# Turning the rounded input on VectorE and placing it by small SBUF transfers, in a feed-forward stage bound by TensorE

**Profiler page.** How to read it: one execution, slowest core, us unless ns; L and a number is a source line. 1 busy time by engine, 2 the same in 40 slices (tenths; PEclk the granted TensorE clock), 3 DMA queues, 4 the chain that set the end, 5 groups by cost and what they waited for, 6 DMA issues and landing times.

```text
span 2100.3 us, 40839 instructions; the slowest of 8 cores (2088.4 to 2100.3 us)
## 1 busy us (share of the span) xinstructions
PE 1993.5 (95%) x13106; PEld 1061.9 (51%) x13106; DVE 1634.0 (78%) x2504; ACT 1292.1 (62%) x2054; POOL 400.7 (19%) x555
## 2 busy tenths in 40 slices
PE   3699999999999999999998899999999999999998
PEld 2355555645555555565555544444444444444553
DVE  3257767677888889999987788878787878787875
ACT  1566776756766766665667776655566565555551
POOL 1112222122323222322321100111101111111112
PEclk9999999999999999999999999999999999999999
DMA  9966666566767665655637211211122221111122
GB/s 181 167 136 168 163 151 169 153 175 160 201 188 204 183 210 170 188 172 164 186 108 215 61 36 36 66 42 39 47 51 51 47 55 38 40 45 41 41 61 70
DMA packets 119151, 245.66 MB, mean 117 GB/s; under 512 B 43275, under 2 KB 57867, under 8 KB 118431
## 3 DMA queue, kind: packets, MB, share of 16 engines
q1 hardware_dynamic: 100527, 193.26, 30.5%
q0 software_dynamic: 18416, 49.81, 15.0%
HBM read 201.60 MB, written 50.34 MB: 120 GB/s over the span
## 4 chain that ended last, share of the span: by engine, by line
PE 80%; issue 7%; DMA 4%; DVE 4%; ACT 3%; DVEq 2%; POOL 1%; SPq 0%; ACTq 0%; POOLq 0%
PE PS L730 21%; PE PS L990 20%; PE PS L866 18%; PE PS L836 10%; PE PS L722 4%; PE PS L821 2%; DMA WBIG<-wo 2%; PE PS L773 1%; DMA WST<-w1t 1%; PE PS L779 1%; PE PS L751 1%; PE PS L791 1%; PE PS L849 1%; DMA XL<-x 1%; ACT QKS L1170 0%
## 5 line engine op out<-in xcount | busy, mean ns | idle before, releaser
L730 PE MATMUL PS<-WBIG,XT 128*128 128x512 bf16 x2560 | 609.3, 382 | 23.0 <-DMA WBIG<-wv 10.9
L730 PEld LDWEIGHTS PS<-WBIG,XT 128*128 128x128 bf16 x2560 | 245.5, 99 | 283.1 <-issue 35.0
L990 PE MATMUL PS<-WBIG 128*128 128x512 fp8e4 x1536 | 360.7, 379 | 7.6 <-DVE WBIG L1703 7.6
L866 PE MATMUL PS<-WST,WBIG 128*128 128x512 bf16 (+2 forms) x1280 | 249.3, 339 | 9.9 <-DVE RP L1522 5.1
L836 PE MATMUL PS<-WBIG,OGT 128*128 128x512 bf16 x1024 | 244.4, 382 | 9.6 <-ACT OSQ L1059 6.6
L990 PEld LDWEIGHTS PS<-WBIG 128*128 128x128 bf16 x1536 | 149.6, 98 | 185.8 <-issue 11.6
L866 PE MATMUL PS<-XL,WBIG 128*128 128x512 bf16 x1024 | 239.6, 379 | 0.4 <-DVE RP L1522 0.3
L1170 ACT ACTIVATE QKS<-PS,CB,CW 128x510 f32<-128x510 f32 (+2 forms) x192 | 140.3, 731 | 126.8 <-PE PS L866 124.7
L1513 DVE SCALAR_TENSOR_TENSOR QKS<-PS,CW,QKS 128x510 f32<-128x510 f32 (+2 forms) x192 | 131.8, 686 | 91.7 <-ACT QKS L1170 91.3
L866 PEld LDWEIGHTS PS<-WST,WBIG 128*128 128x128 fp8e4 x1280 | 123.8, 98 | 117.4 <-issue 15.3
L1046 ACT ACTIVATE GS<-PS 128x512 bf16<-128x512 f32 x124 | 74.1, 598 | 144.8 <-PE PS L730 143.2
(11 more groups left out here) (149 smaller groups left out, 3246.8 us busy)
## 6 DMA issues: line engine op xcount, KB each, us to landing
WST<-w1t SPq DMA_DIRECT2D x64, 512.0 KB, 6.0
WST<-w2t SPq DMA_DIRECT2D x64, 512.0 KB, 5.0
XL<-x SPq DMA_DIRECT2D x32, 512.0 KB, 8.4
X<-x POOLq DMA_DIRECT2D x32, 512.0 KB, 6.5
x1s<-X SPq DMA_DIRECT2D x32, 512.0 KB, 3.3
CTB<-tq SPq DMA_DIRECT2D x31, 512.0 KB, 4.5
CTB<-tk SPq DMA_DIRECT2D x30, 512.0 KB, 5.8
xqs<-XQ SPq DMA_DIRECT2D x32, 256.0 KB, 2.1
```

The source lines that it names most:

```text
L730: mm = t.matmul(bank(n % 2), XT[:, (b % 2) * D + c * 128: (b % 2) * D + (c + 1) * 128], W[:, c * wm + off:c * wm + off + 512], start=(c == ...
L866: mm = t.matmul(hbank(st)[:, 0:n2], W1F[:, c * 4096 + k * 128: c * 4096 + (k + 1) * 128], xqf(w, c, 0, n2), start=(c == 0), stop=(c == 7))
L990: mm = t.matmul(obank(o)[0:m, hf * 512:(hf + 1) * 512], yblk(w, j, c, 1)[:, 0, :], W2F[:, c * 1024 + hf * 512: c * 1024 + (hf + 1) * 512], ...
```

**Timings so far.**

| what | before |
|---|---|
| time, median of 3 (us) | 2102.29 (2095.87 to 2102.98) |
| the profiled execution's own time (us) | 2101.84 |
| its span, slowest core (us) | 2100.3 (cores 2088.4 to 2100.3) |
| granted TensorE clock, all cores | 0.990 to 0.993 |
| TensorE matmul busy | 1993.5 us, 95% |
| VectorE busy | 1634.0 us, 78% |
| ScalarE busy | 1292.1 us, 62% |

**Computes.**

```python
# x: (8, 4096, 1024); one sequence per core
x = x + layernorm(attention(layernorm(x)))
x = x + layernorm(ffn(layernorm(x)))

def bit_linear(x, w):           # x rounded to 8 bits a row, w to -1, 0, 1
    return einsum('bsd,hd->bsh', act_quant(x), weight_quant(w))

def ffn(x):                     # D = 1024, hidden = 4096
    h = bit_linear(x, w1)
    h = depthwise_conv1d(h, conv_w, conv_b)   # 3 taps along the sequence
    return bit_linear(silu(h), w2)
```

**Modification.** The blocks of sets 2 to 8 are no longer turned by TensorE. VectorE's transpose turns each 32x32 square of a loaded block within itself (`XSv`, two buffers in the space of attention tiles that are no longer used), and SyncE then issues sixteen SBUF-to-SBUF transfers that put the squares in their places: each moves 32 partitions x 8 pieces x 32 bf16 values, in runs of 64 bytes. ScalarE's copy out of PSUM goes away for these blocks. The steps at which the blocks are turned move from 8, 15, 22 and 29 of a set's 32 to 5, 11, 17 and 23. The first hidden group of a set waits for the transfers. Sets 0 and 1 keep the TensorE transposes.

```diff
+    XSv = (KT[:], SBB[:])
...
-            at_x[32 * (w - 1) + 7 * j + 8] = b
+            at_x[32 * (w - 1) + 6 * j + 5] = b
...
# SyncE
         def load_xq(b):
             w, j, m = xblk[b]
             r0 = t0s[w] + 128 * j
-            if b >= 2:
+            if b >= XB0 + 2:
+                s.wait_ge(v_xt, b - XB0 - 1)
+            elif b >= 2:
                 s.wait_ge(t_xq, b - 1)
...
+        def place_xq(b):
+            w, j, m = xblk[b]
+            s.wait_ge(v_xt, b - XB0 + 1)
+            s.wait_ge(t_h, 32 * (w - 1))
+            dst = XQFv[w % 2].rearrange("p (c n) -> p c n", c=8)
+            src = XSv[b % 2].rearrange("p (c e n) -> p c e n", c=8, e=4)
+            for a in range(4):
+                for e in range(4):
+                    col = 128 * j + 32 * a
+                    s.dma_start(out=dst[32 * e:32 * e + 32, :, col:col + 32],
+                                in_=src[32 * a:32 * a + 32, :, e, :]
+                                ).then_inc(d_xs[b % 4], 16)
...
             if st - 2 in at_x and at_x[st - 2] + 2 < NXB:
                 load_xq(at_x[st - 2] + 2)
+            if st - 1 in at_x:
+                place_xq(at_x[st - 1])
...
# TensorE
-            if k == 0:
+            if k == 0 and w < 2:
                 t.wait_ge(a_xq, xb_of[(w, nxb_w[w] - 1)] + 1)
+            elif k == 0:
+                for j in range(nxb_w[w]):
+                    b = xb_of[(w, j)]
+                    t.wait_ge(d_xs[b % 4], 256 * xs_no(b))
...
-            if st in at_x:
-                turn_xq(at_x[st])
...
# ScalarE
-            if st in at_x:
-                xq_out(at_x[st])
...
# VectorE
             if main:
                 conv_b(st)
+            if st in at_x:
+                b = at_x[st]
+                v.wait_ge(d_xl[b % 2], 16 * (b // 2 + 1))
+                if b - 2 >= XB0:
+                    v.wait_ge(d_xs[(b - 2) % 4], 256 * xs_no(b - 2))
+                v.transpose(XSv[b % 2], XQTv[b % 2]).then_inc(v_xt, 1)
```

More of the change, by code:

```diff
@@ L206, in build_program @@
     a_qs = sem("a_qs")
+    v_xt = sem("v_xt")
+    d_xs = [sem("d_xs0"), sem("d_xs1"), sem("d_xs2"), sem("d_xs3")]
     v_l4, p_l4e, p_l4p, p_l4r, p_l4 = (sem("v_l4"), sem("p_l4e"), sem("p_l4p"),
@@ L316, in build_program @@
         if w >= 2:
-            at_x[32 * (w - 1) + 7 * j + 8] = b
+            at_x[32 * (w - 1) + 6 * j + 5] = b
+    XB0 = min(at_x.values())
     at_grp, at_slice, at_ln4, at_last = {}, {}, {}, {}
@@ L356, in build_program @@
     for st in range(F1, S_END):
-        if st in at_x:
-            b7.append(("x", at_x[st]))
         if st % 32 == RM_AT and 1 <= st // 32 <= NW:
@@ L363, in build_program, with xs_no @@
     b7_before = {b: a for a, b in zip(b7, b7[1:])}
+    def xs_no(b):
+        return len([x for x in range(XB0, b + 1) if x % 4 == b % 4])
     def hbank(st):
```

**Outcome.** About level: a run takes 0.34% less time than it did.

The changed kernel takes 2091.26 us (median of 14 runs, lowest 2088.62), the one before 2097.18 us (14 runs, lowest 2094.92). The ratio is 0.9966, with a 95% interval of 0.9959 to 0.9974: it is faster by 0.34%, some 7.1 us (5.5 to 8.6). The two medians are over all 14 runs and lie 5.9 us apart; the ratio and its interval leave out the slow runs, in which the cores of one die had a lower granted clock. The profiled execution has a span of 2089.4 us on its slowest core (2079.1 to 2089.4 over the cores).

What follows compares the result with a forecast made beforehand. The prediction took TensorE as the limit in the feed-forward main loop: 2102.3 us, less 11.4 for removed transposes, plus 2 for new VectorE stalls, with transfers fitting, gives 2093 us, range 2085 to 2107.

Steps and rivals of the forecast that it cites:

- The most likely class: Whole kernel: a time within 0.5% of the one before, given 0.47, against 0.37 for faster and 0.16 for slower.
- TensorE's time: Feed-forward main loop: a block's eight transposes hold TensorE, which never idles between hidden groups, for 0.44 us.
- 26 x 0.44 = 11.4 us, all on the path: Feed-forward part: removing the transposes of the 26 blocks of sets 2 to 8 saves 11.4 us in full.
- the whole run's 7.6 us of waits for the rounding: Sign that TensorE is the limit: output matmuls wait only 7.6 us for VectorE's rounding over the whole run.
- VectorE's price: Feed-forward part: one added VectorE pass a block, 1.22 us each, 32 us in all, charged as 2 us of stalls.
- 2 us of new stalls: Feed-forward part: charge for VectorE's added passes, with VectorE four fifths busy and TensorE up to three banks ahead.
- 15 to 20 us a block: DMA side: expected time of a block's sixteen transfers, fitting the 93 us before the next set needs four blocks.
- The rival: Transfers at 26 us a block: TensorE stands some 11 us before each of 7 sets, near 2168 us; slower class 0.16.

**Why the prediction was right in its direction and where a step failed.**

The forecast was 2093 us within 2085 to 2107, from 2102.3 before; measured were 2091.26 us, from 2097.18 in the same runs. Of the forecast gain of 9.4 us, 7.1 (5.5 to 8.6) came. The most likely class, within 0.5%, held. That the time itself came within 1.7 us of the forecast is in part luck: the kernel before took 5.1 us less in these runs than in the three from which the forecast started, and the gain fell short.

**The main cause: TensorE's time.** The forecast read that one block's eight transposes held TensorE for 0.44 us in a stage where it never rested. The part of the kernel in which blocks are turned can be cut into eight stretches of 32 steps, at four small transposes that TensorE makes once in each. Those with four blocks, from the second on, became up to 1.79 us shorter (113.59 to 111.80), 0.45 a block, and that is where the gain comes from. With the turning of these blocks left out altogether, the eight together fell from 850.25 to 839.85 us; with the change they took 841.62. The Trainium skill's page "VectorE: DVE Perf Modes", section "The three transpose paths", gives 390 ns for one 128x128 transpose on TensorE. In this stream of matmuls eight together held the engine for 0.44 us, by the starts of their neighbours, and the measurement decides.

**The step that failed: "26 x 0.44 = 11.4 us, all on the path".** It held for the other 22 blocks, which brought 1.79 us for four when they were not turned at all. The four blocks of set 2 are turned in the first 32 steps of the feed-forward part proper, and those took 91.87 us before and 91.81 after. Even with nothing turned they took 91.30, so that of 1.79 us only 0.57 could be had. TensorE has less to do there than later, 112 output matmuls in place of 256, as the set whose output it computes has two blocks in place of four. VectorE's work is on the path that sets their length: with a part of its convolution left out there (12.6 us of its time) they took 85.05 us on the median core, and with an eighth of TensorE's hidden matmuls left out (6 us) they did not get shorter, 92.8 us at best, of which an estimated 1.9 us come from a dip of the granted clock. The forecast took the whole run's 7.6 us of waits for the rounding as a sign that TensorE is the limit throughout, and did not ask where these waits lie: 6.8 of the 7.6 us are in this one stretch, where TensorE waited 10.6 of 92 us. The upper bound was thus 10.4 us (850.25 to 839.85 with nothing turned), not 11.4. The Trainium skill says it as a general rule: "Sometimes, kernels have multiple regimes, where the most-contended engine changes over time" ("Perfetto Trace Analysis", section "Optimization Strategy"); this trace agrees, with waits of 10.6 us in the first 92 us and 3.0 us in the 758 us behind them.

**VectorE's price: near, in part by luck.** Estimated were 1.22 us a pass, read from an operation of the same size, and 2 us of new stalls, charged without a working; measured were 1.234 us and 1.8 us (841.62 with the change, 839.85 with nothing turned). No row gave the size of the 2 us, and that they came so near is luck. With the turns alone, without transfers, the same part took 841.73 us, so they are the whole of it. In the changed kernel it is 0.5 us in the first stretch, 0.4 in the third, 0.6 in the last, which has no turn of its own, and another 0.5 us in the seventh on three of eight cores. In the last stretch TensorE's one wait for VectorE's rounding grew from 0.6 to 1.2 us. Why just there, I have not followed. In the first stretch the four turns took 4.9 us of VectorE and cost only 0.5, as VectorE waited 4.0 us less for ScalarE than with nothing turned. The Trainium skill's page "Vector Engine (DVE) Microarchitecture Reference", section "The reshape front-end and per-opcode configuration", says that a 32x32 transpose keeps up one element per cycle and lane. At the 0.96 GHz that the Trainium skill's page "VectorE: DVE Perf Modes", section "Specifications", states, 1,024 elements make an estimated 1.07 us. The 1.234 us measured are near that; what the other 0.17 us are, no run shows.

**The transfers: harmless, as forecast, but mis-sized.** Forecast were 15 to 20 us a block. A block took 10.5 us to issue and each transfer landed after 1.9 us, some 12 us in all, against 93 us that a set's four blocks have. The transfers alone, without VectorE's turns, left every stretch as it is with neither, to 0.01 us. The rival took 26 us a block, by the queue's mean of 102 ns a packet, and ended near 2168 us. A piece of 64 bytes took some 10 ns of a DMA engine, a tenth of that mean, which is for 1.9 KB. The rival's sum also counted seven sets of four blocks. The seventh has two, which would have fitted, so that by its own price it comes to 2157 us. The Trainium skill, in "DMA: Bandwidth & Descriptors", section "Why small descriptors are slow (HBM only)", says that transfers within SBUF don't suffer the penalty of small pieces. This trace agrees only in part: the pieces cost the kernel nothing, but a byte in them took some three times as long as in the queue's mean packet (64 bytes in 10.5 ns against 1.9 KB in 102), and there the measurement decides.

**What stays open.** The measured stretches sum to 8.6 us of gain, the whole runs to 7.1 (5.5 to 8.6), so that the first lies at the edge of the second's interval. No turn and no transfer of the change lies outside these stretches. The attention part, which it doesn't touch, ends up to 12 us apart from core to core (1192.8 to 1204.6 us before), and I take the difference for that spread, which isn't shown.

**What to carry to other kernels.**

Work taken from the engine that is busiest on average pays only in the stretches where the others wait for it: cut the trace at marks that return each period, and look at the waits of each stretch before multiplying a saving by its count. VectorE, at some 80%, took 26 turns of 1.23 us at a cost of 0.07 us each, because most of that time lay in its own waits (shown for the first stretch) or, as I read it and no run tested, behind the three PSUM banks between it and TensorE. And price a small SBUF-to-SBUF transfer by its issue, 0.65 us each here, and not by the count of its pieces.

**What the runs showed of the hardware that was not expected.**

- 4,378 packets, 4,096 of them of 64 bytes, took 22.9% of 16 DMA engines over 12.6 us, 10.5 ns each; and transfers of 128 and of 256 pieces took the same time to issue, 0.68 and 0.65 us. Each transfer of 256 pieces shows as 272 packets.
- Eight 128x128 transposes in a stream of matmuls held TensorE for 0.44 us together, though each one's record lasts 0.22 us.
- With 6 us of TensorE's work taken out of a stretch in which it waits for VectorE, that stretch became longer on all eight cores, from 91.8 to between 92.8 and 94.4 us. On core 0 the mean granted clock was 0.83 in the 10 us from 1216 us on, and 1.00 in the next 10 us: part of that time TensorE ran at 1.2 in place of 2.4 GHz. TensorE had waited 2.42 us before the matmuls that start at 1209.72 us and 2.49 us before those that start at 1221.87, and the latter eight took 3.40 us in place of 1.89. In every other run two or three of the eight cores show such a dip in this stretch. One core of the kernel before, with 0.83 from 1200 to 1220 us, took 94.3 us for it where most took 91.8.
